# Graph layers of a four-block network: strips turned in four parts, products five steps behind a closed tile, longer one-hot ring, first weights fetched one stage later

## The edit

Constants: the pair counting of a layer is spread over the steps up to 18 before the last (was 14); a strip is turned by four ScalarE instructions in four steps (was two in one step), and its degrees, its store and its clearing come two to three steps later; products of a node tile begin five steps after it closes (was three) and end at the same step as before; the one-hots have eight groups of four edge tiles (was six, in the same memory); VectorE reads eight places from memory at a time into registers (was four); the weights of the first layer and its bias are fetched at the start of the first layer's stage, not in the edge layout, and the first product and the first output wait for them.

```diff
@@ -94,7 +94,10 @@
 STRIPS_FIRST = 12
 COUNTED = 5
 TAKEN = 9
-SPARE = 14
+SPARE = 18
+TURNS = 4
+HOTS = 8
+READ = 8
 SPACING = 7
 HIGHPIECE = 1
 LOWPIECE = 4
@@ -121,7 +124,7 @@
 
 def begun(b):
 
-    return closed(b) + (3 if b + 2 < TILES else 2) if b + 1 < TILES else left_at(b - 1)
+    return closed(b) + (5 if b + 2 < TILES else 2) if b + 1 < TILES else left_at(b - 1)
 
 
 def left_at(b):
@@ -434,8 +437,7 @@
                                  a[name][EFULL * P:EDGES].rearrange("(t e) -> t e", t=1)).then_inc(loaded, 16)
                 for k in range(LOADS):
                     sp.wait_ge(x_in[k], 16 * (1 + (k == LOADS - 1)))
-                n = self.relational(0, a["L0_gnn_W1"], a["L0_gnn_self_w1"], bias=a["L0_gnn_b1"])(sp, fetched)
-                n += self.gate_weights(a["L0_ffn_WgT"], a["L0_gnn_b2"], self.wsmall[:, 0:D])(sp, fetched)
+                n = self.gate_weights(a["L0_ffn_WgT"], a["L0_gnn_b2"], self.wsmall[:, 0:D])(sp, fetched)
                 for k in range(LOADS):
                     sp.wait_ge(normed, (k + 1) * part_tiles)
                     t = k * part_tiles
@@ -1159,7 +1161,7 @@
             then = [("self", tile_at(closed, t))]
             if not first:
                 then += [("turned", tile_at(left_at, t - 6)), ("gate", tile_at(left_at, t - 9))]
-            b = strip_at(t, 5)
+            b = strip_at(t, 8)
             return [(what, b) for what, b in (*then, ("degree", b if b in strips_here else None)) if b is not None]
 
         order = [use for t in range(steps) for use in misc_at(t)]
@@ -1172,7 +1174,7 @@
             misc_full, misc_out, places_ready, src_hot, pair_hot, count_full, count_added, strip_merged, strip_turned = sem(
                 "misc_full", "misc_out", "places_ready", "src_hot", "pair_hot", "count_full", "count_added", "strip_merged", "strip_turned")
             piece_high_done, piece_low_done, fetched, kept, link = sem("piece_high_done", "piece_low_done", "fetched", "kept", "link")
-            variance, row_rooted, rows_ready, padding_stored = sem("variance", "row_rooted", "rows_ready", "padding_stored")
+            variance, row_rooted, rows_ready, padding_stored, weights_in = sem("variance", "row_rooted", "rows_ready", "padding_stored", "weights_in")
             piece_in, piece_stored, strip_stored, rows_stored = ([sem(f"{n}{s}") for s in range(2)] for n in (
                 "piece_in", "piece_stored", "strip_stored", "rows_stored"))
             cleared = [sem(f"cleared{s}") for s in range(SUMS)]
@@ -1230,14 +1232,14 @@
 
                 def store_strip(b):
                     n = b - strips_here[0]
-                    sp.wait_ge(strip_turned, 2 * (n + 1))
+                    sp.wait_ge(strip_turned, TURNS * (n + 1))
                     sp.dma_start(self.tab_counts[b], turned_strip).then_inc(strip_stored[n % 2], 16)
 
                 def clear_strip(b):
 
                     sp.wait_ge(strip_merged, nth_strip(b) + 1 if b in strips_closed else len(strips_closed))
                     if b in strips_here:
-                        sp.wait_ge(strip_turned, 2 * (b - strips_here[0] + 1))
+                        sp.wait_ge(strip_turned, TURNS * (b - strips_here[0] + 1))
                     begin = b % COUNTS * COUNTROW // 2
                     to = self.counts[:, begin:begin + COUNTROW // 2].rearrange("p (a c) -> p a c", c=ZEROS)
                     of = self.zero.rearrange("p (a c) -> p a c", a=1).broadcast_to([P, CLEARS, ZEROS])
@@ -1246,6 +1248,8 @@
                 if not first:
                     sp.dma_start(self.x_kept.rearrange("(t p) d -> p t d", p=P), self.x[:, :].rearrange("p (t d) -> p t d", d=D)).then_inc(kept, 16)
                     self.load_gate_bias(sp, 0)
+                if first:
+                    self.relational(0, a["L0_gnn_W1"], a["L0_gnn_self_w1"], bias=a["L0_gnn_b1"])(sp, weights_in)
                 for n in range(2):
                     load_piece(n)
                 if first:
@@ -1269,10 +1273,10 @@
                     n = piece_at(t, LOWPIECE + 4)
                     if n is not None and n + 2 < pieces:
                         load_piece(n + 2)
-                    b = strip_at(t, 4)
+                    b = strip_at(t, 7)
                     if b in strips_here:
                         store_strip(b)
-                    b = strip_at(t, 6)
+                    b = strip_at(t, 8)
                     if b in strips_cleared:
                         clear_strip(b)
                 if first:
@@ -1299,9 +1303,9 @@
             def _(act):
                 def onehots(g):
                     tiles = range(g * GROUP, min((g + 1) * GROUP, ETILES))
-                    if g >= HOTROWS:
-                        act.wait_ge(summed, (g - HOTROWS + 1) * GROUP)
-                    h = g % HOTROWS
+                    if g >= HOTS:
+                        act.wait_ge(summed, (g - HOTS + 1) * GROUP)
+                    h = g % HOTS
                     to = self.onehots[:, h * GROUP * SLOTW:(h * GROUP + len(tiles)) * SLOTW]
                     for j, t in enumerate(tiles):
                         last = nc.scalar.activation(to[:, j * SLOTW:(j + 1) * SLOTW], self.iota[:, 0:SLOTW], ACT.Square, scale=-1.0,
@@ -1323,17 +1327,17 @@
                     act.wait_ge(misc_full, nth[what, b] + 1)
                     nc.scalar.activation(to, of, ACT.Copy).then_inc(misc_out, 1)
 
-                def turn_strip(b):
+                def turn_strip(b, k):
                     n = b - strips_here[0]
-                    strip_done(act, b)
-                    if n:
+                    if k == 0:
+                        strip_done(act, b)
+                    if k == 0 and n:
                         act.wait_ge(strip_stored[(n - 1) % 2], 16 * ((n - 1) // 2 + 1))
                         act.wait_ge(misc_full, nth["degree", b - 1] + 1)
                     cells = strip_cells(b, 0, P).rearrange("p (d g) -> p g d", g=TILES)
                     to = turned_strip.rearrange("p (g d) -> p g d", g=TILES)
-                    for k in range(2):
-                        part = slice(k * TILES // 2, (k + 1) * TILES // 2)
-                        nc.scalar.activation(to[:, part, :], cells[:, part, :], ACT.Copy).then_inc(strip_turned, 1)
+                    part = slice(k * TILES // TURNS, (k + 1) * TILES // TURNS)
+                    nc.scalar.activation(to[:, part, :], cells[:, part, :], ACT.Copy).then_inc(strip_turned, 1)
 
                 def relu(b):
                     act.wait_ge(out_taken, b + 1)
@@ -1351,9 +1355,10 @@
                     b = tile_at(left_at, t - 1)
                     if b is not None:
                         relu(b) if first else row_root(b)
-                    b = strip_at(t, 2)
-                    if b in strips_here:
-                        turn_strip(b)
+                    for k in range(TURNS):
+                        b = strip_at(t, 2 + k)
+                        if b in strips_here:
+                            turn_strip(b, k)
                     for what, b in misc_at(t):
                         take(what, b)
                     n = piece_at(t, HIGHPIECE)
@@ -1366,7 +1371,7 @@
                 step = Chain(dve, link)
 
                 def places_of(g):
-                    tiles = slice(g * GROUP, min((g + 1) * GROUP, ETILES))
+                    tiles = slice(g * READ, min((g + 1) * READ, ETILES))
                     _, values = nc.values_load_multi_w_load_instructions(
                         self.at[0:1, tiles], engines=[mybir.EngineType.DVE], min_val=0, max_val=(SUMS - 1) * SUMW + P - 1,
                         skip_runtime_bounds_check_because="edge_layout clamps each tile's first node to its drift")
@@ -1393,6 +1398,8 @@
 
                 def take_out(b):
                     dve.wait_ge(out_full, b + 1)
+                    if b == 0:
+                        dve.wait_ge(weights_in, 16 * (KD + 2))
                     if b >= 2:
                         dve.wait_ge(h_done, b - 1)
                     v.tensor_tensor(self.hn[b % 2][:, :], out_bank(b), self.bias[:, :], ALU.add).then_inc(out_taken, 1)
@@ -1423,7 +1430,7 @@
                     self.normed(self.hn[b % 2][:, :], b).then_inc(rows_ready, 1)
 
                 def count_places_of(j):
-                    tiles = counted[j * GROUP:(j + 1) * GROUP]
+                    tiles = counted[j * READ:(j + 1) * READ]
                     _, values = nc.values_load_multi_w_load_instructions(
                         self.count_at[0:1, tiles[0]:tiles[-1] + 1], engines=[mybir.EngineType.DVE], min_val=0,
                         max_val=((COUNTS - 1) * KEYROW + P - 1) * TILES,
@@ -1474,9 +1481,9 @@
                 dve.wait_ge(places_ready, 1)
                 for t in range(steps):
                     if t < ETILES:
-                        if t % GROUP == 0:
-                            first_nodes = places_of(t // GROUP)
-                        add(t, first_nodes[t % GROUP])
+                        if t % READ == 0:
```

(14 more changed lines are left out.)

## The computation

```python
def _rgcn_layer(x, W, self_w, b, src, dst, edge_type, num_nodes):
    xW = jnp.einsum('ni,rio->rno', x, W)
    msg = xW[edge_type, src]
    agg = jax.ops.segment_sum(msg, dst, num_segments=num_nodes)
    return agg + x @ self_w + b
h = jax.nn.relu(_rgcn_layer(x, W1, self_w1, b1, src, dst, edge_type, N_NODES))
out = _rgcn_layer(h, W2, self_w2, b2, src, dst, edge_type, N_NODES)
...
x = x + _L0_gnn_ref(_layernorm(x), ...)       # the two layers above
x = x + _L0_ffn_ref(_layernorm(x)[None], ...)[0]   # top 2 of 8 experts
x = x + _L1_gnn_ref(_layernorm(x), ...)       # three layers, same edges, degree-normalised
x = x + _L1_ffn_ref(_layernorm(x)[None], ...)[0]   # top 2 of 8 experts
```

## Baseline

| | |
|---|---|
| time, median of 3 | 2127.45 us (2126.66 to 2129.64) |
| profiled execution | 2125.83 us, span 2124.1 us |
| TensorE matmuls busy | 1786.5 us, 84% of the span |
| VectorE, ScalarE, GpSimd busy | 1300.5, 869.5, 886.7 us |
| mean granted TensorE clock | 0.904 of full speed |
| DMA | 432.82 MB, 204 GB/s over the span |

### One profiled run, no edit

One profiled execution on the slowest core, in us unless ns is written; L12 is line 12 of the kernel. 1 busy time (PEld: TensorE's weight loads), 2 busy tenths in 40 slices (PEclk: granted clock), 3 DMA queues, 4 the chain that ended last, 5 costly groups with the idle time before them and its releaser, 6 DMA issues. The chain is left out here.

```text
span 2124.1 us, 35410 instructions
## 1 busy us (share of the span) xinstructions
PE 1786.5 (84%) x10587; PEld 1547.7 (73%) x10587; DVE 1300.5 (61%) x3415; ACT 869.5 (41%) x1896; POOL 886.7 (42%) x860
## 2 busy tenths in 40 slices
PE   3898898877889888837999995799898847999997
PEld 2777787766778777726888884588787746888886
DVE  4766666635666676444666664656455665777774
ACT  3655555524544455301333332455354421333332
POOL 4777777727777777301334331300000001333332
PEclk9999899997998899866999998799999956999998
DMA  6888889877888888556462423377576495224262
GB/s 207 265 283 298 286 288 305 273 254 243 277 280 271 272 291 276 204 192 261 132 216 48 131 39 72 129 247 253 200 253 207 134 353 212 41 41 132 41 218 26
DMA packets 212735, 432.82 MB, mean 204 GB/s; under 512 B 25780, under 2 KB 123936, under 8 KB 208416
## 3 DMA queue, kind: packets, MB, share of 16 engines
q1 hardware_dynamic: 161848, 320.83, 41.9%
q0 software_dynamic: 48096, 106.74, 20.2%
q10 hardware_dynamic: 2568, 2.56, 0.4%
HBM read 256.77 MB, written 113.77 MB: 174 GB/s over the span
## 5 line engine op out<-in xcount | busy, mean ns | idle before, releaser
L1517 PEld LDWEIGHTS ps<-slots,rows 128*128 128x128 f32 x2504 | 374.2, 208 | 107.5 <-ACT slots L1311 35.6
L1517 PE MATMUL ps<-slots,rows 128*128 128x96 f32 x2504 | 391.5, 288 | 54.2 <-ACT slots L1311 27.3
L1547 PE MATMUL ps<-fixed,sums 128*128 128x256 f32 x1280 | 387.2, 417 | 31.9 <-DVE sums L1392 31.9
L1387 DVE TENSOR_TENSOR sums<-sums,ps 128x192 f32 x626 | 220.5, 352 | 268.7 <-PE ps L1517 244.9
L1187 POOL DMA_INDIRECT rows<-tab_h,gidx_node x311 | 304.8, 980 | 100.4 <-issue 89.0
L1187 POOL DMA_INDIRECT rows<-tab_x,gidx_node x305 | 298.5, 979 | 95.8 <-issue 86.2
L2455 ACT ACTIVATE x_all<-ps 128x512 f32<-128x512 f32 x188 | 113.3, 603 | 456.3 <-PE ps L2358 456.3
L2339 PE MATMUL ps<-ring,halves 128*128 x1128 | 291.4, 408 | 7.0 <-DVE halves L2406 3.6
L2370 PE MATMUL ps<-ring,halves 128*128 x752 | 282.3, 409 | 4.0 <-DVE halves L2411 4.0
L1547 PEld LDWEIGHTS ps<-fixed,sums 128*128 128x128 f32 x1280 | 228.6, 205 | 50.6 <-DVE sums L1392 35.8
L2000 PE MATMUL ps<-node_rows,blocks 128*128 128x512 f32 (+1 forms) x1200 | 258.1, 366 | 0.3 <-ACT blocks L1882 0.3
(11 more groups left out here) (253 smaller groups left out, 2706.4 us busy)
## 6 DMA issues: line engine op xcount, KB each, us to landing
ring<-split_weights SPq DMA_DIRECT2D x16, 4096.0 KB, 14.9
split_weights<-fixed SPq DMA_DIRECT2D x176, 256.0 KB
sums<-fixed SPq DMA_DIRECT2D x80, 560.0 KB, 4.9
slots<-tab_counts SPq DMA_DIRECT2D x40, 640.0 KB, 4.1
fixed<-in_ffn_units SPq DMA_DIRECT2D x88, 256.0 KB, 3.7
split_weights<-weight_pieces SPq DMA_DIRECT2D x80, 256.0 KB, 2.5
fixed<-fixed SPq DMA_DIRECT2D x19, 700.0 KB, 7.3
tab_counts<-scratch SPq DMA_DIRECT2D x20, 640.0 KB, 4.8
```

Of the source, the lines that this page charges most:

```text
L1387: v.tensor_tensor(to, to, sums_bank(t).rearrange("p (s w) -> p s w", w=WIN), ALU.add).then_inc(added, 1)
L1517: last = t_.matmul(sums_bank(t)[:, k * SLOTW:(k + 1) * SLOTW], rows[:, s * D + k * P:s * D + (k + 1) * P], self.onehots[:, h * SLOTW:(h + ...
L1547: last = t_.matmul(to, lhs, weights[:, at:at + D], start=(n == 0), stop=(n == PRODUCTS - 1))
```

## Measured

New time over old: 1.0079, so slower.

| | before | changed |
|---|---|---|
| median, 4 runs each | 2127.05 us (2125.06 to 2129.64) | 2144.57 us (2140.50 to 2146.78) |
| profiled span | 2124.1 us | 2145.0 us |
| first gather of the first layer's rows | 33.8 us | 30.7 us |
| first gather of the second layer's rows | 467.1 us | 462.8 us |
| last gather of the second layer | 873.6 us | 881.6 us |

The kernel became slower: ratio 1.0079, 95% interval 1.0061 to 1.0098. The first two stages gained 4.3 us, and the second layer lost 26.7 us: from its first gather to its last one-hot product it took 437.5 us before (904.6 less 467.1) and 464.2 us after. All that follows takes 1219.5 us before and 1218.0 us after. These figures are of one profiled execution each, whose spans differ by 20.9 us where the medians differ by 17.5 us.

What follows compares the result with a forecast made beforehand. GpSimd's gathers were taken to set the pace in both relational layers. Savings of 2 + 5 + 12 = 19 us from 2127.45 gave 2108 us; the stated prediction was 2109 us, range 2097 to 2121 us.

Steps and rivals of the forecast that it cites:

- let TensorE arrive with a smaller lag: Second layer, TensorE's lag when the last gather is issued: about 26 us could go at most, half taken, 12 us less.
- That gathers set the pace: Both relational layers: GpSimd's gathers follow every 1.28 us; the 390 us and 398 us in which they are issued stay.
- That merge waits only make TensorE lag while gathers run: TensorE's waits for the merge of a closed tile, 31.9 us in 24 waits: TensorE only lags and catches up again.
- The weights moved out of the edge layout: Edge layout: the stored table shares its queue with the weights; first gather 2 us earlier, no waiting for them in the layer.
- The first layer's lag: First layer, TensorE's lag when the last gather is issued: about 10 us could go at most, half taken, 5 us less.
- The adverse case: 2.4 MB of weights and denser products put TensorE and row transfers behind; lags stay, 5 us added, 2132 us; slower 0.05.

## Looking back

### Why the prediction was wrong

A gain of 18 us (2109 us, range 2097 to 2121; its terms add to 19 us) was forecast, and a loss of 17.5 us was measured (2144.57 against 2127.05 us, ratio 1.0079, 1.0061 to 1.0098).

**The main cause.** With a node tile's products started five steps after it closes, the transpose of the previous tile's normalised rows comes before the first of these products instead of behind two steps of them. TensorE runs through six steps that hold no product (four before), arrives at the transpose early, and waits there for VectorE's normalisation: 33.3 us in 13 waits in the second layer, where it was 7.3 us in 8. GpSimd's gathers then took 12.3 us more and the second layer 26.7 us more (464.2 against 437.5 us). With the product start alone put back to three steps the changed kernel took 2103.99 us; with the start left at five and only the transpose moved two steps later it took 2110.04 us; on the other side, the kernel before with the product start alone moved to five took 2157.22 us, and with the transpose alone moved two steps earlier 2173.59 us (the kernel before took 2123.42 us beside them). The new wait is in the second layer alone: the first has no normalisation of its outputs in it.

What had covered the transpose was more than three products. Before a tile's first product TensorE also waited for VectorE to merge the closed tile's overhang into the next tile's sums, 23.6 us in 15 waits, and in that time VectorE came closer to the normalisation that stands next in its own queue. The kernel before at one such tile (start us, us, engine, line, operation, idle before and its releaser):

```profile
636.73 1.22 PE L1547 MATMUL ps<-fixed,sums 128*128 128x256 f32 x2 [2.73 <-DVE sums L1392]
...
639.34 0.41 DVE L814 TENSOR_SCALAR hn<-x_all,mean_var,rstd 128x256 f32<-128x256 f32 x1
...
641.32 0.64 PE L1527 MATMUL ps<-ident,hn 128*128 128x128 f32 x2
```

TensorE waits 2.73 us at the first product, the normalised rows are there at 639.75 us, and the transpose at 641.32 us waits for nothing. So the delay did not remove the wait for VectorE. It moved it from the merge to the transpose, whose rows VectorE has ready later than the merged sums: 30.9 us for both together before (23.6 and 7.3 us), 33.3 us for the normalised rows alone after, in fewer and longer waits.

**The step that failed.** The prediction said that products two steps later "let TensorE arrive with a smaller lag", 12 us less in the second layer. It counted on the wait that the delay removes (the merge) and did not ask which other TensorE work of the same steps had been resting on these products for its cover. The lag grew: from the start of the last gather to that of the last one-hot product the second layer took 31.0 us before (904.6 less 873.6) and 45.4 us after (927.0 less 881.6). With products three steps behind and all the rest changed it took 17.6 us, so the 12 us that were forecast for this term are about what the other parts give (13.4 us), without the later products that the prediction counted among its reasons. The whole kernel with products three steps behind was 19.4 us faster than the one before (2103.99 against 2123.42 us), close to the 19 us added up. That this sum fits a kernel without the delay doesn't bear out its terms: which of the other parts gave what was not measured.

**That gathers set the pace** held before and did not hold after. The prediction kept the second layer's gathers at 398 us, as nothing in the change makes one dearer or cheaper; they took 410.7 us. From one such transpose to the next, that is in one node tile of 16 edge tiles, the kernel before took 21.2 us (276.26 us for 13 tiles from 593.41 to 869.67 us), and 16 gathers at 1.28 us take 20.5 us, so TensorE fell behind only slowly. The changed kernel took 23.3 us (280.00 us for 12 tiles from 595.11 to 875.11 us): TensorE had become clearly the slower one. The ring of 32 gathered rows took this up at first: up to 800 us the gathers kept their pace, and from 800 to 860 us GpSimd issued 41 of them where the kernel before issued 48. It now waited for TensorE, up to 3.6 us at a time, 22.9 us in all against 5.5 us. This moved the last gather from 873.6 to 881.6 us.

**Why waits of much the same sum cost so differently.** In the second layer the changed kernel waits 37.3 us for normalised rows up to 960 us, and with the product start alone put back to three steps it waits 33.3 us for merged sums and normalised rows together (26.6 and 6.7 us). But the first are 15 waits of 2.5 us on average, and the merge waits are 15 of 1.8 us. After the wait of 2.42 us shown at 710 us four weight products took 1.97 us, the length of the 1.2 GHz level, against 1.06 us at 2.4 GHz. It was so behind all twelve waits for normalised rows from 595 to 876 us (2.05 to 3.32 us long; the next group of four weight products took 1.78 to 1.97 us, once with another wait of 2.47 us in between), and with products at three behind six of the twelve merge waits from 604 to 856 us.

The busy time between two of these transposes far apart tells idle time and clock apart: 13 node tiles of the kernel before, 12 of the changed one, and 13 of the one with products at three (PE, PEld, DVE, ACT, POOL with counts, then granted clock, DMA share and GB/s):

```profile
593.41:869.67 276.26, 241.03 (x1591) 214.75 (x1591) 184.18 (x589) 135.38 (x350) 210.59 (x216) 0.92 0.84 276
```

```profile
595.11:875.11 280.00, 236.49 (x1477) 209.81 (x1477) 168.08 (x544) 127.22 (x339) 203.48 (x210) 0.86 0.79 258
```

```profile
588.47:858.75 270.28, 239.31 (x1592) 213.75 (x1593) 182.61 (x591) 136.29 (x361) 206.21 (x210) 0.93 0.85 280
```

For one node tile TensorE was busy 18.5 us and idle 2.7 us before, busy 19.7 us and idle 3.6 us after, and busy 18.4 us and idle 2.4 us with products at three. The work of a tile is the same (122 and 123 matmul records), so by this estimate, of the 2.1 us that a tile takes longer than before, about 1.2 us are longer matmuls, at a lower granted clock (0.86 against 0.92), and 0.9 us are idle time; against products at three it is half and half (1.3 and 1.2 us). The Trainium skill's "TensorE: Matmul & The Clock Gate" describes, in "HAM oscillation — how this bites in real kernels", a loop that waits for a DMA in every turn and starts each turn at the throttled rate again. The trace agrees in that, by the 1.97 us groups behind the waits, though here the wait is for VectorE.

**That merge waits only make TensorE lag while gathers run** was right. With products five steps behind and the transpose two steps later there are none of them on record in the second layer, and the kernel took 2110.04 us; with products three steps behind there are 26.6 us of them, and it took 2103.99 us.

**The weights moved out of the edge layout**: 2 us were forecast. The first gather started at 30.7 us in place of 33.8 us, 3.1 us earlier. No wait for them in the layer is on record, though TensorE's waits for gathered rows in the first layer rose from 9.7 to 27.8 us.

**The first layer's lag**: 5 us less was forecast, 3.0 us came, both to the last one-hot product (14.4 us before, 451.5 less 437.1; 11.4 us after, 447.2 less 435.8) and to the end of the layer. From its last gather to the first gather of the second layer it took 30.0 us before (467.1 less 437.1) and 27.0 us after (462.8 less 435.8); 1.9 us of this were lost again in the gathers, which took 392.1 us in place of 390.2 us. With the 3.2 us by which the layer's own gathers began earlier (43.7 against 46.9 us) this is the 4.3 us by which the second layer began earlier.

**The adverse case** named in the prediction, 2132 us, had the traffic of the first layer's weights and the denser products as its reasons and put the loss at 5 us, not 17.5 us. Neither was it: with these weights fetched in the layer and products at three steps the kernel took 2103.99 us, and with ten steps for the 18 products and the transpose later the kernel took 2110.04 us.

### What to carry to other kernels

When work of an in-order engine is delayed to hide one wait, list everything else that stands in the same steps and see what it was being covered by: here products moved two steps back uncovered a transpose that waits for another engine. Moving the delayed work and what follows it together keeps the cover, or not moving either does; both, with the other parts of the change, gave a kernel 0.6 to 0.9% faster than the one before (2110.04 and 2103.99 us against 2123.42 us), where the change as it was made is 0.8% slower. The Trainium skill's "PSUM — Partial Sum Buffer" says, in "Engine vs sequencer instructions", that matmuls start and complete in program order; hence ready gathered rows behind a waiting transpose don't help, and the trace agrees: the one-hot products behind the wait at 710 us start only after the transpose. A wait is worth removing if the engine that has it sets the pace; the merge waits, up to 26.6 us, were not worth anything while gathers did.

### What the hardware showed that was not expected

TensorE's clock fell to the lower level behind waits of 2 to 3 us between dense work: behind the one of 2.42 us shown above, the weight products ran at 1.97 us for four, and so it was behind all twelve such waits between 595 and 876 us. Over the 380 us from 480 to 860 us TensorE was busy for 319.05 us, and the granted clock was 0.85. The prediction had no term for this, and by the estimate above it is about half of what a node tile took longer.
